# Linear attention on one core: projections ordered in runs of two to five between scores and numerators

**Profiler page.** One profiled execution on the slowest core, in us unless ns is written; L12 is line 12 of the kernel. 1 busy time (PEld: TensorE's weight loads), 2 busy tenths in 40 slices (PEclk: granted clock), 3 DMA queues, 4 the chain that ended last, 5 costly groups with the idle time before them and its releaser, 6 DMA issues.

```text
span 1406.9 us, 28336 instructions
## 1 busy us (share of the span) xinstructions
PE 1313.0 (93%) x11314; PEld 945.9 (67%) x11314; DVE 861.0 (61%) x2073; ACT 628.7 (45%) x1140; POOL 382.7 (27%) x350
## 2 busy tenths in 40 slices
PE   6988898789999999999999999999999996899997
PEld 4656666567777777767766666666666674577775
DVE  4677777687655655555447575747475747555553
ACT  4433334254554555465435353535353433344443
POOL 1111211165565555640000000000000000356564
PEclk9999999899999999999999999999999998999999
DMA  7000000100000000000211010111020111000000
GB/s 254 2 1 1 1 2 1 46 1 2 0 1 0 1 0 1 1 1 25 74 43 47 23 48 23 44 27 45 25 46 25 39 36 46 1 8 16 8 16 15
DMA packets 27802, 35.05 MB, mean 25 GB/s; under 512 B 4016, under 2 KB 25528, under 8 KB 26936
## 3 DMA queue, kind: packets, MB, share of 16 engines
q1 hardware_dynamic: 27672, 33.25, 8.4%
HBM read 29.05 MB, written 4.19 MB: 24 GB/s over the span
## 4 chain that ended last, share of the span: by engine, by line
PE 73%; DVE 13%; issue 7%; ACT 3%; POOL 3%; DMA 1%; DVEq 0%; POOLq 0%; SPq 0%; ACTq 0%
PE bank L715 12%; PE bank L717 11%; PE bank L716 11%; PE bank L917 4%; PE bank L1015 4%; PE bank L764 4%; PE bank L895 4%; PE bank L908 3%; PE bank L975 3%; PE bank L848 3%; PE bank L936 2%; PE bank L969 2%; PE bank L881 2%; PE bank L929 2%; DVE top L1507 1%
## 5 line engine op out<-in xcount | busy, mean ns | idle before, releaser
L1387 DVE TENSOR_TENSOR ft<-fs,bank 128x512 f32<-128x512 f32 x192 | 132.1, 688 | 185.2 <-PE bank L717 183.3
L1155 ACT ACTIVATE fs<-bank 128x512 f32<-128x512 f32 x208 | 124.4, 598 | 265.9 <-PE bank L717 265.9
L1618 POOL TENSOR_TENSOR h_lo<-y_or_h,h_hi 128x512 fp32r<-128x512 f32 x144 | 185.6, 1291 | 195.6 <-ACT h_hi L1077 195.2
L717 PE MATMUL bank<-x_hi_r,w_lo 128*128 128x512 f32 x480 | 189.9, 396 | 0.0
L1180 ACT ACTIVATE fs<-bank 128x512 f32<-128x512 f32 x128 | 76.7, 599 | 174.8 <-PE bank L717 174.7
L1425 DVE TENSOR_TENSOR probs<-bank,cst 128x512 f32<-128x512 f32 x128 | 82.2, 685 | 70.7 <-PE bank L895 70.4
L1300 DVE TENSOR_TENSOR probs<-bank,cst 128x512 f32<-128x512 f32 x128 | 85.1, 687 | 63.9 <-PE bank L764 62.7
L1612 POOL TENSOR_TENSOR x_lo<-XT,x_hi_r 128x512 fp32r<-128x512 f32 x24 | 30.8, 1285 | 339.2 <-ACT x_hi_r L1067 339.2
L717 PEld LDWEIGHTS bank<-x_hi_r,w_lo 128*128 128x128 f32 x480 | 90.5, 189 | 21.5
L1618 POOL TENSOR_TENSOR h_lo<-probs,h_hi 128x512 fp32r<-128x512 f32 x64 | 82.9, 1295 | 76.9 <-ACT h_hi L1077 76.8
L715 PE MATMUL bank<-x_hi_r,w_hi 128*128 128x512 f32 x208 | 92.3, 444 | 3.6 <-DVE probs L1387 2.6
(11 more groups left out here) (233 smaller groups left out, 2969.8 us busy)
## 6 DMA issues: line engine op xcount, KB each, us to landing
arena<-den_rows SPq DMA_DIRECT2D x32, 256.0 KB, 5.3
w_ffn<-den_rows SPq DMA_DIRECT2D x32, 256.0 KB, 5.5
w_ffn<-in_w SPq DMA_DIRECT2D x1, 3264.0 KB, 20.9
den_rows<-rden SPq DMA_DIRECT2D x32, 64.0 KB, 1.5
out<-XT SPq DMA_DIRECT2D x8, 256.0 KB, 2.1
XT<-in_x SPq DMA_DIRECT2D x1, 1792.0 KB, 9.0
w_ffn<-in_w SPq DMA_DIRECT2D x1, 1728.0 KB, 12.9
arena<-in_w SPq DMA_DIRECT2D x1, 1536.0 KB, 6.6
```

The source lines that it names most:

```text
L717: return pe.matmul(out_, w_rest, x, start=False, stop=stop)
L1155: act.activation(fs[:, s % 2, :], bank[s % 2][:, :], ACT.Silu).then_inc(f_s[i], 1)
L1387: dve.tensor_tensor(dst, fs[:, s % 2, :], bank[2 + s % 2][:, :], ALU.mult).then_inc(f_t[i], 1)
L1618: pool.tensor_tensor(h_lo[:, s % 3, :], fh[s % 3], h_hi[:, s % 3, :].bitcast(F32), ALU.subtract).then_inc(f_hl[i], 1)
```

**Old kernel.**

| what | value |
|---|---|
| median of three runs | 1411.58 us (1407.26 to 1411.66) |
| the profiled execution, its time | 1408.64 us |
| the profiled execution, its span | 1406.9 us |
| TensorE matmuls, busy | 1313.0 us, 93% |
| VectorE, busy | 861.0 us, 61% |
| ScalarE, busy | 628.7 us, 45% |
| TensorE's granted clock, mean | 0.98 |

**Reference program.**

```python
def _L1_attn_ref(x, Wq, Wk, Wv, Wo):
    q = elu(x @ Wq) + 1.0          # 16 heads of 64
    k = elu(x @ Wk) + 1.0
    v = x @ Wv
    # causal, token by token:
    #   S = S + k_t v_t^T ; z = z + k_t
    #   y_t = (q_t S) / (q_t z + 1e-6)
    return y.reshape(b, t, H * HD) @ Wo
x = _layernorm(x + _L1_attn_ref(x, ...), axis=-1)
```

**Patch.**

```diff
@@ loop2
-        order += parts("num", c, 0) + parts("sc", c + 1, 0, 1) + parts("num", c, 1) + a
-        order += parts("num", c, 2) + parts("sc", c + 1, 2, 3) + parts("num", c, 3) + parts("den", c) + b
-        order += parts("U", c, 0) + parts("kv", c + 2, 0) + parts("U", c, 1) + parts("kv", c + 2, 1) + d
-        order += parts("kv", c + 2, 2, 3) + parts("kT", c + 2)
+        order += parts("num", c, 0) + parts("sc", c + 1, 0, 1) + parts("num", c, 1, 2) + parts("sc", c + 1, 2, 3)
+        order += a + b + parts("num", c, 3) + parts("den", c) + parts("U", c)
+        order += parts("kv", c + 2, 0, 2, 1) + d + parts("kv", c + 2, 3) + parts("kT", c + 2)
@@ TAIL2_AT
-    ("y0", ("num", 0, 1)), ("y1", ("num", 0, 2)), ("wo0", ("U", 0, 0)), ("wo1", ("U", 0, 1)), ("wo2", ("kv", 2, 1)),
-    ("wo3", ("kv", 2, 3)), ("r", ("kT", 2, 0)), ("sq", ("kT", 2, 1)), ("var", ("num", 1, 1)), ("ve", ("num", 1, 1)),
-    ("pow", ("num", 1, 1)), ("bc", ("num", 1, 3)), ("xo", ("num", 1, 3)),
+    ("y0", ("num", 0, 1)), ("y1", ("num", 0, 2)), ("wo0", ("U", 0, 0)), ("wo1", ("U", 0, 1)), ("wo2", ("kv", 2, 0)),
+    ("wo3", ("kT", 2, 0)), ("r", ("kT", 2, 1)), ("sq", ("num", 1, 0)), ("var", ("num", 1, 2)), ("ve", ("num", 1, 2)),
+    ("pow", ("num", 1, 2)), ("bc", ("num", 1, 3)), ("xo", ("num", 1, 3)),
```

**After the run.** The edit cost 0.63% of the run time.

| what | before | after |
|---|---|---|
| median of 20 runs | 1410.05 us | 1417.84 us |
| ratio, with its 95% interval | | 1.0063 (1.0048 to 1.0079) |
| the profiled execution, its time | 1408.64 us | 1414.66 us |
| the profiled execution, its span | 1406.9 us | 1412.8 us |
| TensorE matmuls, busy | 1313.0 us | 1305.3 us |

The change makes the kernel slower by 0.6%: 7.8 us by the medians, 8.9 by the ratio. TensorE is busy for less time and waits more. The lines of the source moved up by one (L881 of before is L880 of after).

The account below looks back on a forecast made before the run. TensorE, nearly always busy and in order, was taken as the bound; some 10 us saved against waits summed to +0.4 us a group, about +3 us over seven, so from 1411.6 to 1413 us, range 1405 to 1420.

Parts of the forecast that it names:

- this copy (0.5 us): Key chain before kT1: ScalarE now also copies kv2 before kv1, 0.5 us, one reason for a longer wait at kT1.
- the wait that it feared: TensorE at kT1, which needs kv1's feature map first: about 1.0 us in chunk 3, about 0.5 in chunk 1.
- the terms of chunks 0 and 2: Per group: chunk 0 -0.54 us, with no wait at kT1; chunk 2 +0.3 us, from the state update gating kv3.
- that of chunk 1: Per group: chunk 1 +0.15 us, with kT1 waiting about 0.5 us, d and the routing sigmoid beside it.
- its two reasons: kT1 in chunk 3: kv1 comes third among the projections instead of second, and ScalarE copies kv2 (0.5 us) before kv1.
- each run saved gives about 0.18 us: TensorE's projections: one standing alone costs 0.88 us, one inside a run 0.70, so each run saved gives about 0.18.
- 8 runs in each of seven groups: Runs of projections saved: 8 in each of seven groups, 2 in the last, 58 in all, some 10 us.
- swallows its two saved runs: Chunk 2: TensorE's wait at the state update, 1.3 us at most, takes up the gain of two saved runs, 0.36 us.
- an update now also gates kv3: Chunk 2: U1's update, behind a further routing part, now holds back kv3, costing about 0.3 us more.

**Why the kernel became slower, and what the prediction had right and wrong.**

The tokens go through in groups of 512, four chunks (0 to 3) to a group. Of a chunk TensorE does, among others, two projections of keys (kv0, kv1) and two of values (kv2, kv3), and then the transposes kT0 and kT1 of the keys.

**The main cause.** The change runs the value projection kv2 ahead of the key projection kv1. The keys of kv1 need relu and exp on ScalarE and a combination on VectorE, their feature map, before kT1 can transpose them. In chunk 3 that took 2.81 us from kv1's first matmul before the change and 2.78 after, so the chain isn't longer. What covers it is: TensorE's own work between kv1's first matmul and kT0's took 2.21 us before and 1.46 after, because one projection (0.70 us) fewer stands there. TensorE's waits at these transposes rose from 0.5 to 13.1 us. The swap of kv1 and kv2 made alone, in the kernel before, took 1423.12 us against 1411.48 (1.0100); the changed kernel with the keys put first again took 1407.79 us (0.9986). The run of key and value projections alone, with the queries left in their places, cost 1.52 us a group; the queries set side by side alone gave 0.38 back; together that is the 1.14 us that a group lost (chunk 1 -0.21, chunk 2 +0.93, chunk 3 +0.42).

**ScalarE's copy.** ScalarE works in list order too, so it now copies kv2's values before kv1's relu. The prediction named this copy (0.5 us) beside kv1's later place. It hardly mattered: in chunk 3 the relu started 0.08 us after kv1's last matmul had ended, in place of 0.03; with the swap made alone 0.04. Every run that moved kv1 moved it in both engines' lists, so it is the trace and not a run that tells the two apart. In chunk 1, where ScalarE has more to do, it was 0.19 in place of 0.03.

**Direction and time.** The prediction said 1413 us in a range from 1405 to 1420, slower a little more likely than faster, a draw likeliest. 1417.84 us came, 1.0063, inside the range. The sign was right and so was the wait that it feared; the size was about a third of what came, +0.4 us a group against +1.14, with the terms of chunks 0 and 2 each more than 0.5 us too low and that of chunk 1 0.36 too high.

**The wait at kT1 in chunk 3.** Forecast: 1.0 us in place of 0.3, +0.5 net. The two transpose units together took 1.05 us more than where nothing waits, in place of 0.35 (TensorE's idling by the profile is 0.84 and 0.15), and the chunk +0.42. The term was right; of its two reasons only kv1's later place carried it.

**Chunk 1.** Forecast +0.15, measured -0.21. The wait of 0.5 us came (the transposes took 0.54 us longer, 0.36 of it idling). What was too small is the gain: besides the two projections it made the two state updates neighbours (1.10 us against twice 0.63) and shortened the norm's broadcast (0.98 against 1.09). The step that failed is "each run saved gives about 0.18 us": in chunk 1 two runs fewer gave 0.75 us before the wait took its part.

**Chunk 0.** Forecast -0.54, measured 0.00. The step that failed is the count of stretches that disappear, "8 runs in each of seven groups". In chunk 0 the projections stood beside output products, and those are matmuls on 128x128 tiles as well. A projection between a denominator and an output product took 0.80 us, and the output product behind it 1.81; without the projection in front the output product took 1.91. The list had four stretches of 128x128 units there before and has four after; nothing was saved.

**Chunk 2.** Forecast +0.3, measured +0.93, and this is the largest miss. In this chunk TensorE waits for VectorE's state update, which stands behind VectorE's routing. The prediction let this wait swallow the two saved runs and added 0.3 us because an update now also gates kv3. Of that 0.19 us came: the two projections behind the wait took 1.89 us in place of 1.70. Two terms were missing:

- kv1 now stands behind this wait, in kv2's old place, so its keys are late for kT1 here too. TensorE idled 0.47 us there, and the two transpose units took 1.62 us in place of 1.25, +0.37. The prediction had no wait at kT1 in chunk 2.
- The wait itself ended later: 14.04 us after the chunk's start in place of 13.67, +0.37. VectorE's routing begins behind the last feature map of chunk 1 and reaches the first state update of chunk 2 a fixed 13.3 us later, in five orders that left the routing in its place (13.32 to 13.36). After the change it began 1.70 us behind kT0 in place of 0.81. So the 0.21 us that chunk 1 had saved were lost at the state update, and 0.16 more. The step that failed is that this wait "swallows its two saved runs" and no more.

Routing was the place where a part of the delay showed, and not a cost of its own. With parts 5 to 8 of the routing moved out of chunk 2 in both orders, the wait at the state update went, kT1 in chunk 2 waited 0.85 us in place of 0.47, and over chunks 0 to 2 the changed order was still 0.70 us slower (0.72 without the move). The whole group's distance grew to between 1.2 and 2.2 us, since the move made a wait for the routing weights in chunk 3, 0.83 us in the changed order and 0.27 on average in the other.

**The denominators.** In chunk 2 they waited 0.6 us for masks, since two projections of queries now stand ahead of the last numerator. The prediction left that wait out. It cost nothing: with that half of the change alone the same unit waited 2.5 us in all, chunk 2 took 16.63 us against 16.62, and the kernel 1408.2 us against 1411.48 (0.9978). TensorE waits for the state update behind it in any case (1.21 us there, 1.32 before).

**What stays open.** In whole runs the loss is 7.8 us by the medians and 8.9 by the ratio, between the two profiled executions 6.0. The steady groups show 1.14 us each, some 8 us for seven; the rest of the trace differs by a few microseconds either way (one idle stretch of 2.19 us before a denominator, with no wait that the profile shows, stands in the trace of before alone of these two). A part of that is the spread between executions, 1403 to 1415 us for the same kernel, and it wasn't taken apart.

**What to carry to other kernels.**

When an in-order engine's list is regrouped, follow each product to its consumer through the engines between, and count the work that the in-order engine still has between the two: here one place in the list was 0.70 us of cover. The unit with the longest chain behind it (here two activations, one combination, one transpose) goes first in the run, the one that only needs a copy last. Ask too what stands behind the same result in another engine's list, as here the routing on VectorE. And count what a run saves by the borders between kinds of matmul that disappear, with all neighbours in the count, and not by the number of runs of one kind.

**What the runs showed of the hardware.**

A border between matmuls on 128x128 tiles and on smaller tiles cost TensorE about 0.1 us on each side in these traces: a projection between two units of smaller tiles took 0.88 us from its start to the next start, in the middle of a run 0.70, and one followed by 128x128 transposes 0.70 as well. Two state updates of 128x64 tiles side by side took 1.10 us, and 0.63 each with a projection between them. The change of number format (fp32r to f32) isn't what costs here, since projections ran into f32 transposes and into f32 output products with no loss at their end (0.71 us from start to start in both cases). The Trainium skill (TensorEngine Tiling (Array Packing), Key Properties) says that "Changing tiling mode (not just tile) drains the TensorE"; the traces fit this, with 0.1 us a border and the zero in chunk 0. No run here varied the tile shape by itself.

Batches of like matmuls didn't bring a higher clock, since there was none to win: the granted clock was 1.00, full speed, from 820 to 940 us before and after the change, while TensorE was busy for 58.5 us of each 60 before and for 57.2 and 56.3 after. The Trainium skill (Perfetto Trace Analysis, Matmul Optimizations) says: "The matmul engine dynamically scales power based on utilization, so it's important that matmuls execute back-to-back in batches." No run here shows the power; in this stretch the clock gained nothing by longer batches.
